# Layer 0 of the last four batches as a 2x2 block product with seven block products

**Profiler page.** How to read it: one execution, slowest core, us unless ns; L and a number is a source line. 1 busy time by engine, 2 the same in 40 slices (tenths; PEclk the granted TensorE clock), 3 DMA queues, 4 the chain that set the end, 5 groups by cost and what they waited for, 6 DMA issues and landing times.

```text
span 630.7 us, 10021 instructions
## 1 busy us (share of the span) xinstructions
PE 622.4 (99%) x3912; PEld 563.1 (89%) x3912; DVE 409.1 (65%) x628; ACT 330.8 (52%) x430; POOL 7.2 (1%) x15
## 2 busy tenths in 40 slices
PE   8999999999999999999999999999999999999996
PEld 6988888888888888899999999999999999999996
DVE  4761422242143454998878878979979979969752
ACT  5441121112013443876686686677776766866551
POOL 2200000000000000000000000000000000000000
PEclk9999999999999999999999999999999999999999
DMA  8622382253216974996876876786786786576411
GB/s 343 259 68 100 107 328 67 68 193 108 68 67 201 313 227 165 384 363 245 324 240 201 312 236 214 300 235 208 297 250 211 299 237 218 177 223 207 130 68 68
DMA packets 49809, 131.25 MB, mean 208 GB/s; under 512 B 5730, under 2 KB 23138, under 8 KB 48738
## 3 DMA queue, kind: packets, MB, share of 16 engines
q1 hardware_dynamic: 45442, 122.75, 57.4%
q10 hardware_dynamic: 4320, 7.87, 3.3%
HBM read 105.43 MB, written 25.17 MB: 207 GB/s over the span
## 4 chain that ended last, share of the span: by engine, by line
PE 91%; DMA 4%; DVE 2%; SPq 1%; issue 1%; ACT 1%; POOL 0%; ACTq 0%
PE sums L340 91%; DMA w_raw<-in_w 2%; DMA in<-x 1%; SPq L213 1%; SPq L210 1%; DVE in L700 0%; SPq L207 0%; PE sums L430 0%; DVE w_lo L694 0%; ACT stage L617 0%; SPq L219 0%; ACT w_hi L534 0%; DVE x_stage L769 0%; DVE gated L746 0%; DVE gated L756 0%
## 5 line engine op out<-in xcount | busy, mean ns | idle before, releaser
L340 PE MATMUL sums<-in,hi_ring 128*128 128x256 f32 (+1 forms) x1536 | 261.5, 319 | 0.3 <-DMA in<-x 0.3
L340 PEld LDWEIGHTS sums<-in,hi_ring 128*128 128x128 f32 x1536 | 219.9, 191 | 17.3 <-DMA in<-x 0.5
L795 DVE TENSOR_TENSOR lo_ring<-raw,hi_ring 128x1024 fp32r<-128x1024 f32 x128 | 156.2, 1221 | 20.3 <-ACT hi_ring L583 19.7
L583 ACT ACTIVATE hi_ring<-raw 128x1024 fp32r<-128x1024 f32 x128 | 135.0, 1054 | 25.8 <-DVE raw L783 17.6
L340 PE MATMUL sums<-in,lo_ring 128*128 128x256 f32 x1024 | 143.2, 283 | 0.0
L340 PEld LDWEIGHTS sums<-in,lo_ring 128*128 128x128 f32 x1024 | 135.9, 191 | 5.0
L340 PE MATMUL sums<-in,w_hi 128*128 128x512 f32 x512 | 136.2, 398 | 0.8 <-ACT w_hi L534 0.5
L340 PEld LDWEIGHTS sums<-in,w_hi 128*128 128x128 f32 x512 | 92.9, 188 | 18.6 <-DVE in L700 1.1
L769 DVE TENSOR_TENSOR x_stage<-sums,x_stage 128x512 fp32r<-128x512 f32 x32 | 22.0, 691 | 118.1 <-ACT x_stage L562 118.1
L783 DVE TENSOR_TENSOR raw<-raw,w_full 128x1024 f32<-128x1024 f32 x64 | 78.1, 1221 | 26.0 <-ACT raw L572 25.5
L562 ACT ACTIVATE x_stage<-sums 128x512 fp32r<-128x512 f32 x32 | 19.1, 598 | 140.9 <-PE sums L340 134.6
(11 more groups left out here) (76 smaller groups left out, 276.0 us busy)
## 6 DMA issues: line engine op xcount, KB each, us to landing
raw<-in_mask SPq DMA_DIRECT2D x64, 512.0 KB, 4.8
raw<-in_w SPq DMA_DIRECT2D x64, 512.0 KB, 4.1
x<-x_stage SPq DMA_DIRECT2D x64, 256.0 KB, 2.7
in<-x SPq DMA_DIRECT2D x8, 2048.0 KB, 8.7
raw_x<-in_x SPq DMA_DIRECT2D x16, 512.0 KB, 6.5
out<-stage ACTq DMA_DIRECT2D x30, 256.0 KB, 4.3
w_raw<-in_w SPq DMA_DIRECT2D x8, 512.0 KB, 11.5
w_full<-in_w SPq DMA_DIRECT2D x8, 512.0 KB, 4.4
```

The source lines that it names most:

```text
L340: mm = pe.matmul(o, w, v, start=first and n == 0, stop=last and n == len(parts) - 1, skip_group_check=True)
L583: act.activation(hi_ring[:, q % RING, :, :], raw[:, q % RAW_RING, :, :], ACT.Copy).then_inc(hi_ready, 1)
L795: dve.tensor_tensor(lo_ring[:, q % RING, :, :].rearrange(flat), raw[:, q % RAW_RING, :, :].rearrange(flat), hi_ring[:, q % RING, :, :].bit ...
```

**Timings so far.**

| what | before |
|---|---|
| time, median of 3 runs (lowest to highest) | 632.4 us (632.22 to 632.48) |
| the profiled execution: its own time / its span | 632.46 us / 630.7 us |
| TensorE busy, share of the span | 622.4 us, 99% |
| VectorE busy / ScalarE busy | 409.1 us, 65% / 330.8 us, 52% |
| TensorE's share of the chain that ended last | 91% |
| granted TensorE clock, share of full speed | 0.998 |
| DMA over the span | 131.25 MB, mean 208 GB/s |

**Task.**

```python
x = x + (x @ W0.T + 2.0 * lora(x))             # layer 0: top-2 gates over 8 experts of rank 16
x = x + (x @ W1.T + b1 + coeff[b] * (x @ (2 * mask[b] - 1)))   # layer 1
x = x + x @ W2[ids[b]].T                       # layer 2
x = x + 2.0 * (x @ B3[ids[b]].T) @ A3[ids[b]].T                # layer 3, rank 16
```

**Modification.** Duos 2 and 3 together become one "quad". With the inner and the output dimension of the weight halved, and the two duos as the two column blocks of x, their layer-0 base product is computed with seven block products of 48 matmuls each (four output tiles, four inner tiles, three matmuls) in place of eight. Four weight sums and four activation sums are formed beside duos 0 and 1 (`SUMS_AT`), split into high and low parts, written to DRAM and read back into the places of blocks no longer used. Some products stay in PSUM and are accumulated upon; others are added on VectorE into `part`. The down product of duo 3 runs by itself between two block products. The first eight layer-1 tiles are loaded from the end of the fifth and the sixth block product on; no layer-1 tile is multiplied inside layer 0 any more.

```diff
-LEAD = 3
+HALF = KT // 2
+QUAD = 2
+SUMS_AT = [(0, 3), (0, 4), (0, 5), (0, 7), (1, 0), (1, 2), (1, 4), (1, 5)]
...
 # sync engine: loads and stores
+            load_sum_tiles(0)
+            made = 0
+            for n in range(QUAD):
+                for c in range(QUARTERS):
+                    load_x(n + 1, c)
                 for i in range(OT):
                     store_x1(n, i)
-                    if n == DUOS - 1:
-                        if i + 1 < OT:
-                            load_tile(i + 1, None)
...
+                    if (n, i) in SUMS_AT:
+                        store_sums(made)
+                        made += 1
+                        if made < len(SUMS_AT):
+                            load_sum_tiles(made)
...
+            load_w_sum(1, far, near)
+            load_in1(0)
+            sp.wait_ge(product_done, HALF)
+            load_x_sum(1, 0)
+            load_w_sum(2, near, near)
...
+            for i in range(HALF, OT):
+                store_x1(QUAD, i)
+            for q in range(RAW_RING):
+                load_tile(q, None)     # waits for product_done, HALF * (5 if q < HALF else 6)
+            for i in range(OT):
+                store_x1(QUAD + 1, i)
             load_in1(1)
-            for q in range(RAW_RING + 3, len(TILES)):
+            for q in range(RAW_RING, len(TILES)):
...
 # tensor engine
+            def quarter_product(b, rows, cols, j, place, first):
+                for k in range(HALF):
+                    w = w0_hi[:, rows.start + j, cols.start + k, :]
+                    product(bank[b], [(w, in0[place // 2][:, place % 2, 0, k, :]), (w, in0[place // 2][:, place % 2, 1, k, :])],
+                            first and k == 0, False)
+                product(bank[b], [(w0_lo[:, rows.start + j, cols.start + k, :], in0[place // 2][:, place % 2, 0, k, :])
+                                  for k in range(HALF)], False, True, product_done)
+            def quad():
...
+                for j in range(HALF):
+                    free_bank(QUAD, j)
+                    quarter_product(j, near, near, j, 0, True)
+                for j in range(HALF):
+                    pe.wait_ge(first_copied, j + 1)
+                    quarter_product(j, near, far, j, 1, False)
+                    up0(QUAD, j)
+                down(QUAD + 1)
...
+                for j in range(HALF):
+                    pe.wait_ge(x1_sum_ready, j + 1)
+                    quarter_product(j, near, far, j, 0, True)
+                pe.wait_ge(w_sum_landed[3], 32)
+                for j in range(HALF):
+                    pe.wait_ge(part_read, 2 * HALF + j + 1)
+                    quarter_product(j, near, near, j, 3, False)
+                    up0(QUAD + 1, j)
+                for j in range(HALF):
+                    if j > 0:
+                        pe.wait_ge(x1_sum_ready, HALF + j)
+                    up0(QUAD + 1, HALF + j, last_bank(j), True)
...
-            for n in range(DUOS):
+            for n in range(QUAD):
                 for i in range(4 if n == 0 else 0, OT):
...
-                    if n == DUOS - 1 and i >= LEAD:
-                        layer1(i - LEAD, 0, i - LEAD)
...
+                turn(n + 1)
+            quad()
...
 # vector engine, beside duos 0 and 1 (the scalar engine makes the high parts)
+                    if (n, i) in SUMS_AT:
+                        add_sums(SUMS_AT.index((n, i)))      # four 512-column adds
...
                     if i == 5:
                         choose(n + 1)
+                    if (n, i) in SUMS_AT:
+                        split_sums(SUMS_AT.index((n, i)))    # one 2048-column subtract
                     if i == 6:
                         gate(n + 1)
```

More of the change, by code:

```diff
@@ L108, in cond_resid_kernel @@
         w0_lo = placed(at_w0_lo, "w0_lo", [P, OT, KT, P], F32R)
-        in0 = [placed(at_in0[s], f"in0_{s}", [P, 2, KT, COLS], F32R) for s in range(2)]
-        w0_raw = placed(at_in0[1], "w0_raw", [P, OT, KT, P], F32)
+        in0 = [placed(at_in0 + s * 32 * KB, f"in0_{s}", [P, 2, 2, HALF, COLS], F32R) for s in range(2)]
+        w0_raw = placed(at_in0 + 32 * KB, "w0_raw", [P, OT, KT, P], F32)
         raw_x = placed(at_raw_x, "raw_x", [P, QUARTERS, 2 * COLS], F32)
@@ L117, in cond_resid_kernel @@
         wr_raw = placed(at_in1 + 8192, "wr_raw", [P, KT, EXPERTS], F32)
+        at_parts = region(16 * KB)
+        part = [placed(at_parts + s * 8 * KB, f"part{s}", [P, HALF, COLS], F32) for s in range(2)]
+        sum_raw = placed(at_in1, "sum_raw", [P, 4, COLS], F32)
+        sum_full = placed(at_in1 + 8 * KB, "sum_full", [P, 4, COLS], F32)
+        sum_lo = placed(at_in1 + 8 * KB, "sum_lo", [P, 4, COLS], F32R)
+        sum_hi = placed(at_parts, "sum_hi", [P, 4, COLS], F32R)
         at_stage = region(8 * KB)
         x1_stage = placed(at_stage, "x1_stage", [P, 2, 2, COLS], F32R)
+        x1_sum = sb("x1_sum", [P, 2, COLS])
         gated = sb("gated", [P, TT, ER])
@@ L187, in cond_resid_kernel @@
         l0_done, x1_hi_ready, x1_lo_ready = sem("l0_done"), sem("x1_hi_ready"), sem("x1_lo_ready")
+        sum_landed, sum_diag, sum_step = sem("sum_landed"), sem("sum_diag"), sem("sum_step")
+        sum_ready, sum_hi_ready, sum_lo_ready = sem("sum_ready"), sem("sum_hi_ready"), sem("sum_lo_ready")
+        sum_stored = sem("sum_stored")
+        w_sum_landed = [sem(f"w_sum_landed{s}") for s in range(4)]
+        x_sum_landed = [sem(f"x_sum_landed{s}") for s in range(4)]
+        product_done, first_copied, part_read = sem("product_done"), sem("first_copied"), sem("part_read")
+        x1_sum_ready = sem("x1_sum_ready")
         w1_diag, sign_ready, full_ready = sem("w1_diag"), sem("sign_ready"), sem("full_ready")
@@ L207, in load_x, with load_sum_tiles, store_sums, load_w_sum @@
                 sp.dma_start(raw_x[:, c, :], x[n, c]).then_inc(x_landed[c], 16)
+            def load_sum_tiles(m):
+                if m == 0:
+                    sp.wait_ge(awr_lo_ready, 1)
+                    sp.wait_ge(b0_lo_ready, 1)
+                else:
+                    sp.wait_ge(sum_ready, m)
+                if m < HALF:
+                    for h in range(2):
+                        sp.dma_start(sum_raw[:, 2 * h:2 * h + 2, :].rearrange("p a c -> p (a c)"),
+                                     w0[m + HALF * h]).then_inc(sum_landed, 16)
+                else:
+                    k = m - HALF
+                    for s, (n, h) in enumerate(((QUAD, 0), (QUAD + 1, 0), (QUAD, 1), (QUAD + 1, 1))):
+                        sp.dma_start(sum_raw[:, s, :], x[n, 2 * h + k // 2, :, k % 2 * COLS:(k % 2 + 1) * COLS]
+                                     ).then_inc(sum_landed, 16)
+            def store_sums(m):
+                sums_of = w_sums if m < HALF else x_sums
+                sp.wait_ge(sum_lo_ready, m + 1)
+                for h, tile in enumerate((sum_hi, sum_lo)):
+                    sp.dma_start(sums_of[:, :, h, m % HALF, :].rearrange("s p c -> p s c"),
+                                 tile[:, :, :].bitcast(F32)).then_inc(sum_stored, 16)
+            def load_w_sum(s, rows, cols):
+                for h, w in enumerate((w0_hi, w0_lo)):
+                    sp.dma_start(w[:, rows, cols, :].rearrange("p o k c -> p o (k c)").bitcast(F32),
+                                 w_sums[s, :, h, :, :]).then_inc(w_sum_landed[s], 16)
+            def load_x_sum(s, place):
+                slot = in0[place // 2][:, place % 2, :, :, :].rearrange("p h k c -> p (h k c)")
+                sp.dma_start(slot.bitcast(F32), x_sums[s].rearrange("p h k c -> p (h k c)")).then_inc(x_sum_landed[s], 16)
             def load_w0(i):
@@ L286, in _ @@
                     load_flat(ids_row[:, :], ids.partition_broadcast(1), ids_landed)
-            for n in range(DUOS):
[L289 to L293, removed]
+            load_sum_tiles(0)
[3 more added lines that the diff above has]
+                    load_x(n + 1, c)
                 for i in range(OT):
                     store_x1(n, i)
-                    if n == 1 and i == 0:
-                        load_in1(0)
-                    if n == DUOS - 1:
-                        if i + 1 < OT:
-                            load_tile(i + 1, None)
-                        if 1 <= i <= 3:
-                            load_tile(RAW_RING + i - 1, None)
+                    if (n, i) in SUMS_AT:
[3 more added lines that the diff above has]
+                            load_sum_tiles(made)
+            for c in range(QUARTERS):
+                load_x(QUAD + 1, c)
+            near, far = slice(0, HALF), slice(HALF, OT)
+            sp.wait_ge(sum_stored, 32 * len(SUMS_AT))
+            sp.wait_ge(l0_done, OT * QUAD)
+            load_w_sum(1, far, near)
[3 more added lines that the diff above has]
+            load_w_sum(2, near, near)
+            for i in range(HALF):
+                store_x1(QUAD, i)
+            sp.wait_ge(product_done, 2 * HALF)
+            load_w_sum(0, near, far)
+            load_x_sum(2, 1)
```

(214 more changed lines are left out.)

112 lines of the change are left out of this document (62 added, 50 removed).

**Outcome.** The kernel now needs 13.1% more time.

The changed kernel took 715.5 us, median of 4 runs (713.24 to 717.47), against 632.4 us before: 1.131 times as long (95% interval 1.128 to 1.135), 83 us slower. The profiled execution took 717.47 us, with a span of 715.7 us. The matmuls left out are gone (3864 in place of 3912), but TensorE is busy only 87% of the span: 625.6 of 715.7 us.

The account below looks back on a forecast made before the run. The prediction took TensorE to bound the kernel, busy 99% of the span. Its terms, 632.4 - 10.9 + 2 + 3.5, gave 627.0 us; it predicted 626.5 us, range 621.5 to 630.5.

Parts of the forecast that it names:

- Seven block products in place of eight save 10.9 us: Layer-0 base product of the quad: 48 matmuls left out, at 0.228 us each, save 10.9 us.
- The down product by itself costs nothing: Last down product: alone about 7.5 us; interleaved it stretches two tiles of 6.15 us by nearly as much.
- The sums cost 2 us at the turns: Before the two turns: adds and low split push the gate about 3 us later, 1 us of stall each.
- 3.5 us at the handover: Handover to layer 1: late tile loads, behind stores and second-batch activations, and VectorE's slow catching up stall 3.5 us.
- a VectorE that does not catch up: Handover to layer 1: VectorE needs 1.22 + 1.22 + 0.9 us a tile and cannot catch up quickly.
- strongest rival: Handover: stores, activations and refilled ring come one after another, TensorE idle, some 13 us lost, 634.5 us; chance of slower 0.07.

**Why the prediction of 626.5 us was wrong.**

The main cause of the 83 us (715.5 in place of 632.4 us) is that the sums were made in eight rounds of load, add, split and store that stand strictly one behind the other, 19.4 us each, inside the instruction streams that also evacuate and gate. With the sums left out the kernel took 649.7 us, 65.9 us less; with all their arithmetic kept and only their transfers (all stores, seven of the eight loads) and the waits for them left out, 654.7 us, 61 us less; and with all arithmetic and all bytes kept, but the next load issued ahead of the stores, 682.0 us, 33.5 us less.

- **Seven block products in place of eight save 10.9 us: right.** 48 matmuls are gone, and twelve of them take 2.72 us in the quad (from 284.78 to 287.50 us), 0.227 us each as forecast.
- **The down product by itself costs nothing: right.** It took 7.5 us (226.84 to 234.36 us); beside the tiles of the first duo it stretches two of them to 20.2 us (41.96 to 62.13 us) in place of 12.3, by 7.9 us.
- **The sums cost 2 us at the turns: the step that failed.** The forecast counted only some 5 us of VectorE work for each round, let four PSUM banks hide it, and left 1 us of stall at each turn; the store and the load of a round it put at nothing, without a reason. A round also holds these: 2.0 us of issue, 9.5 us of load queued behind 2 MB of stores, 0.9 us on GpSimd and 1.9 us on ScalarE. At 19.4 us against 11.4 us of tiles a round, the delay adds up from round to round. It is paid where TensorE needs the gate itself and not a bank: TensorE ran without a wait from 36 to 74.5 us and then stood 25.2 us at the first turn, whose gate follows the third round, and 22.7 us at the second. The Trainium skill, page "DMA: Bandwidth & Descriptors", section "Queues, rings and completion order", says that each DMA engine consumes a queue's descriptors in ring order; the trace agrees, with the load landing in a median of 9.1 us behind the stores and 4.6 us ahead of them, though loads and stores that share the same DMA engines could look alike, and no run separates the two. The waits at the turns and of the first rank product behind one of them were 56.6 us, in place of the 2 us forecast.
- **Lower clock: not in the forecast.** From 80 to 100 us, in the wait at the first turn, the granted clock was 0.50 of full speed (1.2 in place of 2.4 GHz), and sixteen matmuls behind it took 5.34 us in place of 3.81; over six restarts of the changed kernel after waits of 2.2 us or more the first group alone is late by 1.5, 1.3, 1.0, 0.7, 1.8 and 1.8 us, 8 us in all.
- **3.5 us at the handover: too small, and in part for another reason.** It was put down to late layer-1 tiles, behind the load of the second batch's activations, said to wait for all stores. That load stands behind the issue of the last stores (it went out at 327.9 us) but does not wait for them to land, and TensorE never waited for it; the tile loads behind it did come late (ScalarE waited 4.1 us for one, to 338.0 us), and TensorE lost 0.8 us there. The actual wait, 10.1 us, is for a PSUM bank that VectorE evacuates late. The last four layer-0 tiles start within 3.1 us (306.16 to 309.29 us), and for each pair of them VectorE waits until stores of the pair before have landed (2.7 and 2.9 us). With the sums left out, two more staging places cut the wait from 10.2 to 4.8 us (645.8 us in place of 649.7). What stays fits a VectorE that does not catch up, as forecast: it was 9 us behind when it reached these tiles, and had stood idle for 8.5 us before, until the first layer-1 tile was loaded. How much of the wait that late tile causes was not tested.
- **Not foreseen: 6.3 us inside the quad.** The fourth block product waited for its operands with the DMA share at 1.03. With the sums left out the wait was 8.4 us; with the same bytes issued in the order of need it was gone, but a later wait grew by 4.3 us, and the kernel took 644.7 us in place of 649.7.

The bill, for the two profiled executions, 717.47 and 632.46 us, 85.0 us apart: TensorE was idle for 90.1 us of the span in place of 8.3, 81.8 us more, of which the seven largest groups of waits are 80.0. It was busy for 625.6 us in place of 622.4, though 10.9 us of matmuls are gone, so the others took 14.1 us longer; 8.1 of these are the first groups after the six restarts, and the rest was not split further. 81.8 + 14.1 - 10.9 is 85.0 us.

The terms of the forecast add up to 627.0 us, and it gave 626.5. Its strongest rival, 634.5 us, was the handover (with the 2 us at the turns left out of that sum), which is not what cost most: at its true size, with the wait inside the quad and their lower clock, it makes the kernel 16.8 us slower than before, 649.7 us without the sums. So even perfectly hidden sums would not have made this version faster.

**What to carry to other kernels.**

Where side work runs beside the engine that bounds the kernel, price it by its whole round trip (store, queue, load, adds, splits), not by the busy time of the engine that does it, and compare that with the spacing of the slots it is given: where the round is longer, the delay grows with every round, and in-order engines pass it to whatever stands behind. Issue the next load ahead of the present stores (33.5 us here), give the sum a buffer of its own beside the low part that is being stored (14.6 us more), and expect the next wait at whatever still has a single buffer, here the high part. Where a tight stretch ends in several results at once, check that their staging is as deep as there are results.

**What the runs showed of the hardware.**

A 0.5 MB load issued behind two 1 MB stores on the same queue landed in a median of 9.1 us, and in 4.6 us when issued ahead of them, while the second store's own landing did not suffer (7.6 us and 6.6 us). During the wait of 8.4 us inside the quad (the kernel without the sums), with TensorE idle, DMA moved 436 GB/s; the Trainium skill, page "DMA: Bandwidth & Descriptors", section "Specifications", gives 435 GB/s as the ceiling of the fabric on the SBUF side and about 358 GB/s as the HBM limit of a core. In this stretch, on one core, the trace agrees with the first of the two.
